# An expert layer behind masked attention: the overflow table cut into groups, full-height transposes, a longer warm-up and three drains

## The chip, the cores and the metric

The program runs on one core of a Trainium2 chip. The metric is the device time of one execution in microseconds. Before the change it is 853.19 us, the median of 3 runs (852.85 to 854.11). The profile shows one further execution, of 853.65 us.

## What is computed

The reference, cut to what matters (N = 2048 rows, D = 256, 8 heads, E = 16 experts with a hidden width of 1024, two experts per row):

```python
def gnn(x1, x2, v, adj):                      # 8 heads of 32
    scores = einsum('hnd,hmd->hnm', heads(x1) * SCALE, heads(x2))
    scores = where(adj > 0, scores, NEG_FILL)
    return merge(einsum('hnm,hmd->hnd', softmax(scores), heads(v)))

def ffn(x):
    w, idx = top_k(x @ Wg + bg, 2)
    w = softmax(w)                            # over the two chosen
    out = 0
    for e in range(16):
        h = gelu(x @ W1[e] + b1[e])
        out += combine(w, idx)[:, e] * (h @ W2[e] + b2[e])
    return out

x = x + gnn(layernorm(x), x2, v, adj)
x = x + ffn(layernorm(x))
```

## The kernel before

The kernel has two stages in one program. Each engine runs a list of instructions written out by hand, in order, and the engines meet at semaphores.

**Attention stage (to about 581 us).** It walks over 16 tiles of 128 rows. For the tiles before the last two, GpSimd and VectorE route the rows between other work; for the last two VectorE does it alone in the functions named `last_...`. Routing finds the two experts of each row, its place in the region of each expert, and scatters the normalised row with its id and weight into `slots_x` in DRAM (L404 to 413, an indirect transfer from GpSimd). `ahead` counts how many rows each expert has.

**Expert stage.** It handles 16 blocks, one per expert: blocks 0 and 1 are experts 0 and 1 with 320 rows each, the other 14 are sorted by how many rows they have and get widths of 320, 320, 312, 304, ... 264, 256 and then 256 (L1068). A block's rows come in pieces of 128, so blocks 0 to 10 have a third piece, of 64, 64, 64, 64, 56, 48, ... 8 rows, and blocks 11 to 15 have two pieces. What does not fit is the overflow: a table names up to 15 extra blocks, and behind the last block every engine reads from it how many extra blocks there are (`extras`, L1175).

In block s, in chunks c = 0 to 7 of the hidden width, TensorE (L1610 to 1620) does `up(s, c)`, six products of 128 columns by the block's width, and then `down(s-1, c-1)`, six products of the block before. Every product is done as three terms (high by high, high by low, low by high), so each operand is split in a high and a low part: ScalarE copies the high part (`up_high` L1238, `down_high` L1368, `x_high` L1375) and VectorE subtracts for the low one (`up_low` L1248, `down_low` L1506, `x_low` L1512, `split_hidden` L1518 and L1520). ScalarE also does the gelu of each chunk (L1382).

VectorE's order in a block is: hidden chunk c, behind chunks 1 and 2 the two splits of this block's second weights, behind chunks 3 and 5 the two splits of the next block's first weights, behind chunk 4 the next block's x. `up(s+1, 0)` on TensorE waits for both weight splits and x_low (L1569 and 1570). Behind chunk 3 of block 0, ahead of the split of block 1's first weights, stands `find_extras` (L1466): 29 small VectorE instructions on one partition, most of which wait for the one before. It makes the overflow table.

At chunk 4 TensorE transposes the rows of the next block (`transpose_rows`, L1558): for each of the two halves of D, one transpose for each piece, with as many rows as the piece has. Ahead of block 0, after the biases, it runs `keep_warm(8)`: 8 rounds of 8 products of 128 by 128 bf16 ones whose output is not used; then it waits for the rows of block 0.

SP's queue loads rows and weights in this order: behind the last value product and the last scatter, the rows of blocks 0 and 1; then for each s the first weights of block s+2, its rows (behind the read of block s's ids on GpSimd), its second weights.

GpSimd, in block s, scatters the output of block s-2 with an accumulating indirect transfer per piece (L1339, which waits for ScalarE's `y_sb`), waits for those transfers, and then reads ids and weights of block s (`read_meta`, L1327 and 1328). ScalarE's `add_weighted` and SP's row load of block s+2 wait for that read.

Of the kernel before, what the change touches and what calls it, by code (L numbers as in the profile page):

```python
# [15 lines left out]
def attention_stage(nc, ctx, shared, experts, x, adj, x2, v, wg, bg, x1, slots_x, first_rows, region):  # L16
    ident, ones, ahead, scattered = shared.ident, shared.ones, shared.ahead, shared.scattered
    t_done, s_done, pv_done, x1_out = shared.t_done, shared.s_done, shared.pv_done, shared.x1_out
    E = wg.shape[1]
# [4 lines left out]
    P = 128  # L24
    NT = N // P
# [226 lines left out]
    def gpsimd(pool):  # L252
# [166 lines left out]
        pool.wait_ge(last_id, 1)  # L419
        last_rows_of(NT - 2)  # L420
        last_scatter(NT - 2)
        last_rows_of(NT - 1)
        last_scatter(NT - 1)

# [617 lines left out]
    return Programs(sync, gpsimd, scalar, vector, tensor)  # L1042


FirstSteps = namedtuple("FirstSteps", "load_biases load_weights split_up_high split_up_low order_consts")


def expert_stage(nc, ctx, shared, x1, w1, b1, w2, b2, slots_x, block_rows, region):
# [5 lines left out]
    P = 128  # L1054
# [102 lines left out]

    const_step, const_ready = sem("const_step"), sem("const_ready")
    order_step, order_consts, turns_ready = sem("order_step"), sem("order_consts"), sem("turns_ready")
    step, table_ready, pool_waited = sem("step"), sem("table_ready"), sem("pool_waited2")  # L1160
    b_in, b_tr, b_ready = sem("b_in"), sem("b_tr"), sem("b_ready")
    w1_in, w2_in, sx_in = ([sem(f"{n}_in{i}") for i in range(2)] for n in ("w1", "w2", "sx"))
# [36 lines left out]
    def order_consts_made(pool):  # L1199
# [10 lines left out]
        pool.wait_ge(order_step, 2)  # L1210
        nc.gpsimd.tensor_tensor(out=key_off[:, :], in0=key_off[:, :], in1=turn[:, :], op=ALU.subtract).then_inc(order_consts, 1)

    def load_up(sp, e, i):
        sp.dma_start(w_raw[:, i, 0:W1C].rearrange("p (k h) -> p k h", k=DC),
                     w1_p[bass.ds(e, 1)].rearrange("a p k h -> p (a k) h")).then_inc(w1_in[i], 16)
# [37 lines left out]
    def sync(sp):  # L1253
        def load_rows(s, row, i):
            n = width(s) // P
            rest = width(s) - n * P
            sp.dma_start(x_in[:, i, 0:n, :], slots_x[bass.ds(row, n * P), :].rearrange("(c p) w -> p c w", p=P)
                         ).then_inc(sx_in[i], 16)
            if rest:
                sp.dma_start(x_in[0:rest, i, n, :], slots_x[bass.ds(row + n * P, rest), :]).then_inc(sx_in[i], 16)  # L1260

        sp.wait_ge(pv_done, 2 * NT)
        sp.wait_ge(scattered, 16 * TOPK * NT)
        load_rows(0, 0, 0)
        load_rows(1, region, 1)
        sp.wait_ge(turns_ready, 1)

        for s in range(E - 2):
            e = expert_of_block(sp, s + 2)
            sp.wait_ge(w1_lo, DC * s + DC)  # L1270
            sp.sem_inc(sp_waited, 1)
            load_up(sp, e, s % 2)
            sp.wait_ge(xt_done, DC * s + DC)
            sp.sem_inc(sp_waited, 1)
            sp.wait_ge(meta_done, s + 1)
            sp.sem_inc(sp_waited, 1)
            load_rows(s + 2, e * region, s % 2)
            sp.wait_ge(w2_lo, PIECES * s + PIECES)
            sp.sem_inc(sp_waited, 1)
            load_down(sp, e, s % 2)  # L1280

        def extra(j, s):
            e = expert_of(sp, j)
            row = sp.value_load(row_i[0:1, bass.ds(j, 1)], min_val=0, max_val=E * region - B)
            end = sp.value_load(region_end_i[0:1, bass.ds(e, 1)], min_val=0, max_val=E * region - B)
            n = B // P
            sp.dma_start(slots_x[bass.ds(end, n * P), :].rearrange("(c p) w -> p c w", p=P),
                         fill_row[:, :].unsqueeze(1).to_broadcast([P, n, WIDTH])).then_inc(filled, 16)
            sp.dma_start(slots_x[bass.ds(end + n * P, B - n * P), :], fill_row[0:B - n * P, :]).then_inc(filled, 16)
            load_up(sp, e, 0)  # L1290
            load_down(sp, e, 0)
            sp.wait_ge(filled, 32 * j + 32)
            load_rows(s, row, 0)

        extras(sp, extra)

    def gpsimd(pool):
# [48 lines left out]
        for s in range(E):  # L1346
            if s >= 2:
                scatter_block(s - 2)
            read_meta(s, s % 2, loads_to(s))
        scatter_block(E - 2)  # L1350
        scatter_block(E - 1)

# [88 lines left out]
    def vector(dve):  # L1441
# [21 lines left out]
            do(red(out=turn_fp[:, :], in_=chosen[:, :, :], axis=AX.X, op=ALU.add))  # L1463
            nc.vector.tensor_copy(turn_i[:, :], turn_fp[:, :]).then_inc(turns_ready, 1)

        def find_extras():  # L1466


            dve.wait_ge(const_ready, 1)
            do(tt(chosen[:, :, :], place[:, :].unsqueeze(2).to_broadcast([1, SORTED, SORTED]),  # L1470
                  turn[:, :].unsqueeze(1).to_broadcast([1, SORTED, SORTED]), ALU.is_equal))
            do(tt(chosen[:, :, :], chosen[:, :, :], room_of[:, :].unsqueeze(1).to_broadcast([1, SORTED, SORTED]), ALU.mult))
            nc.vector.memset(room[:, 0:FIXED], float(B))
            do(red(out=room[:, FIXED:E], in_=chosen[:, :, :], axis=AX.X, op=ALU.add))
            nc.vector.memset(room_step[:, E - 1:E], 0.0)
            do(tt(room_step[:, 0:E - 1], room[:, 1:E], room[:, 0:E - 1], ALU.subtract))
            do(tt(starts[:, :, :], starts[:, :, :], room[:, :].unsqueeze(2).to_broadcast([1, E, MOST]), ALU.add))
            do(nc.vector.tensor_copy(region_end_i[:, :], ahead[0:1, :]))
            do(tt(count_e[:, :], ahead[0:1, :], begin_e[:, :], ALU.subtract))
            do(tt(over[:, :, :], count_e[:, :].unsqueeze(2).to_broadcast([1, E, MOST]), starts[:, :, :], ALU.is_gt))  # L1480
            do(red(out=extra_e[:, :], in_=over[:, :, :], axis=AX.X, op=ALU.add))
            do(tt(tri_n[:, :, :], tri[:, :, :], extra_e[:, :].unsqueeze(1).to_broadcast([1, E, E]), ALU.mult))
            do(red(out=end_e[:, :], in_=tri_n[:, :, :], axis=AX.X, op=ALU.add))
            do(tt(ended[:, :, :], end_e[:, :].unsqueeze(1).to_broadcast([1, EXTRAS, E]), nth[:, :, :], ALU.is_le))
            do(red(out=expert_fp[:, :], in_=ended[:, :, :], axis=AX.X, op=ALU.add))
            do(tt(ended_n[:, :, :], ended[:, :, :], room_step[:, :].unsqueeze(1).to_broadcast([1, EXTRAS, E]), ALU.mult))
            do(red(out=room_fp[:, :], in_=ended_n[:, :, :], axis=AX.X, op=ALU.add))
            do(tt(room_fp[:, :], room_fp[:, :], room[:, 0:1].to_broadcast([1, EXTRAS]), ALU.add))
            do(tt(ended_n[:, :, :], ended[:, :, :], extra_e[:, :].unsqueeze(1).to_broadcast([1, EXTRAS, E]), ALU.mult))
            do(red(out=before_fp[:, :], in_=ended_n[:, :, :], axis=AX.X, op=ALU.add))  # L1490
            do(ts(expert_fp[:, :], expert_fp[:, :], float(E - 1), None, ALU.min))
            do(tt(before_fp[:, :], nth[:, :, 0], before_fp[:, :], ALU.subtract))
            do(ts(before_fp[:, :], before_fp[:, :], 0.0, float(MOST - 1), ALU.max, ALU.min))
            do(ts(before_fp[:, :], before_fp[:, :], float(B), None, ALU.mult))
            do(tt(before_fp[:, :], before_fp[:, :], room_fp[:, :], ALU.add))
            do(ts(row_fp[:, :], expert_fp[:, :], float(region), None, ALU.mult))
            do(tt(row_i[:, :], row_fp[:, :], before_fp[:, :], ALU.add))
            do(nc.vector.tensor_copy(expert_i[:, :], expert_fp[:, :]))
            nc.vector.tensor_copy(extras_i[:, :], end_e[:, E - 1:E]).then_inc(table_ready, 1)
# [28 lines left out]
        for s in range(E):  # L1528
            for c in range(HC):
                split_hidden(s, s % 2, c)  # L1530
                if c in (1, 2):
                    down_low(s, s % 2, c - 1)
                if c == 3 and s == 0:
                    find_extras()
                if c in (3, 5) and s < E - 1:
                    up_low(dve, s + 1, 1 - s % 2, c // 2 - 1)
                if c == 4 and s < E - 1:
                    x_low(s + 1, 1 - s % 2)
# [12 lines left out]
    def tensor(pe):  # L1551
# [6 lines left out]
        def transpose_rows(s, i, loaded):  # L1558
            pe.wait_ge(sx_in[i], loaded)
            wait(pe, x_lo, DC * s)  # L1560
            for k in range(DC):
                for q, (at, rows) in enumerate(pieces(s if isinstance(s, int) else E)):
                    last = nc.tensor.transpose(xt_ps[k][:, at:at + rows], x_in[0:rows, i, q, k * P:k * P + P],  # L1563
                                               ident2[0:rows, 0:rows])
                last.then_inc(xt_done, 1)

        def up(s, i, c):
# [36 lines left out]
        pe.wait_ge(b_in, 32)  # L1604
        nc.tensor.transpose(yT_ps[0][:, 0:E * HC], b1_nat[:, :], ident2[0:E * HC, 0:E * HC])
        nc.tensor.transpose(yT_ps[1][:, 0:E * DC], b2_nat[:, :], ident2[0:E * DC, 0:E * DC]).then_inc(b_tr, 1)
        keep_warm(8)
        transpose_rows(0, 0, loads_to(0))

        for s in range(E):  # L1610
# [22 lines left out]

        extras(pe, extra)

    return FirstSteps(load_biases, load_weights, split_up_high, split_up_low, order_consts_made), Programs(sync, gpsimd, scalar, vector, tensor)


def layer(nc, x, adj, x2, v, wg, bg, w1, b1, w2, b2, out):
# [75 lines left out]
```

## Time and profile before

| what | value |
|---|---|
| median of 3 runs | 853.19 us |
| profiled execution, its own time | 853.65 us |
| its span | 851.9 us |
| TensorE busy | 791.9 us (93%) |
| VectorE busy | 673.8 us (79%) |
| ScalarE busy | 657.7 us (77%) |
| GpSimd busy | 304.3 us (36%) |
| last products of TensorE in block 15 | 830.56 us to 836.33 us |
| last scatter issued | 841.78 us |

The busy times are sums over the whole span. The page also cuts the span into 40 slices of 21.3 us. TensorE has nine tenths or more in nearly all of them; the exceptions are the first two, the three from about 554 to 618 us, where the attention stage ends and the expert stage begins, and the last. The granted TensorE clock is full in nearly all slices and lower (0.7) in the two from 575 to 618 us and in the last. Times in the rows are microseconds from the start of the span; a mean in the rows is of one instruction.

### The profile page before, as it was taken

Reading aid. Unit: us, or ns where it says so; the run is one execution under the profiler, and the core shown is the slowest. Engines: PE = TensorE matmul, PEld = TensorE weight load, DVE = VectorE, ACT = ScalarE, POOL = GpSimd, SP = SyncE. Lnnn points to the kernel's source line nnn. Section 1 sums busy time; section 2 is a strip of 40 time slices with the busy share of each in tenths; the row PEclk is TensorE's granted clock in tenths of the full one; section 3 lists DMA queues with packets and bytes.
Section 4 is the critical chain, followed back from the end, with each engine's and each line's share of the span. In section 5 each row is a group of like instructions: output and inputs, shape, how many; then the busy total and the mean of one; then the engine's idle time right before and its main releaser. Section 6 shows DMA issues by size and latency. Waiting matters only on the chain. (4 is left out here: it accounts for less than half of the span.)

```text
span 851.9 us, 24434 instructions
## 1 busy us (share of the span) xinstructions
PE 791.9 (93%) x8846; PEld 690.6 (81%) x8846; DVE 673.8 (79%) x1488; ACT 657.7 (77%) x1047; POOL 304.3 (36%) x673
## 2 busy tenths in 40 slices
PE   5799999999999999999999999975499999999992
PEld 4578888888888888888888888864499999999992
DVE  6888888888888888888888888864877677787870
ACT  5499998998899899899989889951366676768751
POOL 6211225335334244344254252233005334354342
PEclk9899999999999999999999999997799999999997
DMA  9921202112012022022021020063245566677621
GB/s 292 274 61 28 45 2 58 36 24 57 27 34 57 21 39 58 14 47 58 3 57 41 20 57 27 2 229 120 58 160 139 145 185 182 175 201 234 180 43 21
DMA packets 54645, 74.76 MB, mean 88 GB/s; under 512 B 4732, under 2 KB 47356, under 8 KB 54524
## 3 DMA queue, kind: packets, MB, share of 16 engines
q1 hardware_dynamic: 45372, 56.34, 20.9%
q0 software_dynamic: 9152, 16.85, 12.0%
q8 instruction: 71, 1.16, 0.6%
q14 instruction: 50, 0.41, 0.2%
HBM read 65.68 MB, written 16.37 MB: 96 GB/s over the span
## 5 line engine op out<-in xcount | busy, mean ns | idle before, releaser
L907 PE MATMUL ps<-ident,scores 128*128 128x128 f32 x2048 | 275.6, 278 | 2.8 <-DVE probsT L820 1.4
L907 PEld LDWEIGHTS ps<-ident,scores 128*128 128x128 f32 x2048 | 227.0, 141 | 53.5 <-ACT probsT L498 20.4
L498 ACT COPY probsT<-ps 128x512 f32<-128x512 f32 x384 | 212.4, 588 | 59.5 <-PE ps L907 59.5
L472 ACT ACTIVATE scores<-scores,row_min 128x2048 f32<-128x2048 f32 x127 | 256.1, 2017 | 1.6 <-DVE row_min L705 1.6
L705 DVE CUSTOM_DVE_ANT_0 scores<-ps,mask,row_min 128x1024 f32<-128x1024 f32 x128 | 164.3, 1284 | 31.3 <-DVE row_min L683 20.8
L683 DVE CUSTOM_DVE_ANT_0 scores<-ps,mask 128x1024 f32<-128x1024 f32 x128 | 156.5, 1223 | 35.8 <-PE ps L890 32.9
L890 PE MATMUL ps<-keysT,queriesT 96*128 96x512 f32 x512 | 156.0, 422 | 5.7 <-issue 2.4
L926 PE MATMUL ps<-probsT,values 128*32 128x128 f32 x4096 | 137.9, 276 | 0.8 <-DVE outT L827 0.8
L1339 POOL DMA_INDIRECT out<-y_sb,ids x43 | 77.9, 1811 | 136.0 <-ACT y_sb L1399 123.2
L926 PEld LDWEIGHTS ps<-probsT,values 128*32 128x32 f32 x4096 | 104.2, 109 | 21.8 <-issue 21.8
L1382 ACT ACTIVATE hid<-ps,b1T 128x256 f32<-128x256 f32 (+8 forms) x128 | 64.2, 502 | 53.7 <-PE ps L1575 37.1
L890 PEld LDWEIGHTS ps<-keysT,queriesT 96*128 96x128 f32 x512 | 86.1, 191 | 23.6 <-DVE row_min L705 8.7
L820 DVE COPY probsT<-ps 128x512 f32<-128x512 f32 x128 | 88.4, 690 | 2.8 <-PE ps L907 2.0
L1575 PE MATMUL ps<-xT_hi,w_hi 128*128 128x256 f32 (+8 forms) x256 | 78.8, 308 | 11.8 <-DVE w_lo L1248 10.7
L1575 PE MATMUL ps<-xT_lo,w_hi 128*128 128x256 f32 (+8 forms) x256 | 76.8, 300 | 0.0
L1590 PE MATMUL ps<-hT_hi,w_hi 128*128 128x256 f32 (+8 forms) x256 | 76.7, 300 | 0.0
L1575 PE MATMUL ps<-xT_hi,w_lo 128*128 128x256 f32 (+8 forms) x256 | 76.7, 300 | 0.0
L1518 DVE CAST hT_hi<-hid 128x256 fp32r<-128x256 f32 (+8 forms) x128 | 39.6, 309 | 46.4 <-ACT hid L1382 46.4
L1590 PE MATMUL ps<-hT_hi,w_lo 128*128 128x256 f32 (+8 forms) x256 | 75.5, 295 | 0.0
L1590 PE MATMUL ps<-hT_lo,w_hi 128*128 128x256 f32 (+8 forms) x256 | 75.4, 294 | 0.0
L1520 DVE TENSOR_TENSOR hT_lo<-hid,hT_hi 128x256 fp32r<-128x256 f32 (+8 forms) x128 | 58.5, 457 | 4.4
L1575 PEld LDWEIGHTS ps<-xT_hi,w_hi 128*128 128x128 f32 x256 | 49.4, 193 | 13.0 <-DVE w_lo L1248 10.9
(226 smaller groups left out, 1072.0 us busy)
## 6 DMA issues: line engine op xcount, KB each, us to landing
w_raw<-in_L_ffn_W SPq DMA_DIRECT2D x32, 1024.0 KB, 6.9
mask<-in_adj POOLq DMA_DIRECT2D x16, 512.0 KB, 6.3
slots_x<-probsT SPq DMA_DIRECT2D x16, 260.0 KB, 7.3
x_in_sb<-slots_x SPq DMA_DIRECT2D x16, 260.0 KB, 2.9
scores<-in_L_gnn_x SPq DMA_DIRECT2D x4, 512.0 KB, 7.7
x_q<-in_x SPq DMA_DIRECT2D x16, 128.0 KB, 2.2
probsT<-in_x SPq DMA_DIRECT2D x1, 2048.0 KB, 14.6
values<-in_L_gnn_v SPq DMA_DIRECT2D x1, 2048.0 KB, 18.5
```

The lines of the kernel that those rows point to most:

```text
L472: nc.scalar.activation(buf, buf, ACT.Exp, bias=row_min[:, 1, g % 4:g % 4 + 1], scale=-1.0, accum_out=row_sum[:, bass.ds(t * H + g, 1)]).th ...
L498: nc.scalar.copy(probsT[:, g, BPG * grp:BPG * grp + BPG, :], t_ps[grp % 2][:, :].rearrange("p (c n) -> p c n", n=P)).then_inc(act_ev, 1)
L683: nc.vector.tensor_tensor_reduce(out=scores[:, h % SM, 0:HALF], in0=s_ps[0][:, :], in1=masks[odd][:, 0:HALF], scale=1.0, scalar=3e38, op0= ...
L705: nc.vector.tensor_tensor_reduce(out=scores[:, h % SM, HALF:N], in0=s_ps[1][:, :], in1=masks[odd][:, HALF:N], scale=1.0, scalar=row_min[:, ...
L820: nc.vector.tensor_copy(out=probsT[:, g, BPG * grp:BPG * grp + BPG, :], in_=t_ps[grp % 2][:, :].rearrange("p (c n) -> p c n", n=P)).then_i ...
L890: last = nc.tensor.matmul(s_ps[half][:, c * BANK:c * BANK + BANK], queriesT[:, h, :], keysT[:, h, m:m + BANK], start=True, stop=True)
L907: last = nc.tensor.transpose(t_ps[grp % 2][:, i * P:i * P + P], scores[:, h % SM, m:m + P], ident[:, :])
L926: last = nc.tensor.matmul(o_ps[DH * i:DH * i + DH, 0:P], values[:, c, h * DH:h * DH + DH], probsT[:, h, c, :], start=c == 0, stop=c == NT - 1,
L1339: pool.indirect_dma_start(out=x1[:, :], out_offset=bass.IndirectOffsetOnAxis(ap=ids[0:rows, i, q:q + 1], axis=0), in_=y_sb[0:rows, i, q, : ...
L1382: nc.scalar.activation(hid[:, c % 2, 0:n], h_ps[c % 2][:, 0:n], ACT.Gelu, bias=b1T[:, bass.ds(HC * e + c, 1)]).then_inc(gelu_done, 1)
L1575: last = nc.tensor.matmul(h_ps[c % 2][:, 0:columns(s)], w[:, i, at:at + P], x[:, i, k, 0:columns(s)], start=t == 0, stop=t == len(terms) - 1)
L1590: last = nc.tensor.matmul(yT_ps[k][:, 0:columns(s)], w[:, i, at:at + P], x[:, i, c, 0:columns(s)], start=c == 0 and t == 0, stop=c == HC - ...
```

## The change

- `find_extras` is cut into eight functions with the same instructions in the same order. They run behind hidden chunk 0 of blocks 2 to 9, one in each, in place of all behind chunk 3 of block 0.
- `transpose_rows` transposes 128 rows of every piece, also where the piece has fewer. So that the rows behind a short piece hold numbers, GpSimd sets the third pieces of `x_in` to zero once (`clear_rows`), after the last value product, between the scatters of the last two tiles; SP waits for that before it loads the first rows.
- `keep_warm` runs 13 rounds in place of 8.
- GpSimd runs a `drain` behind `read_meta` of blocks 2, 8 and 14.

```diff
@@ attention stage, gpsimd
         last_rows_of(NT - 2)
         last_scatter(NT - 2)
+        experts.clear_rows(pool)
         last_rows_of(NT - 1)
         last_scatter(NT - 1)
@@ expert stage
+    def clear_rows(pool):
+        pool.wait_ge(pv_done, 2 * NT)
+        nc.gpsimd.memset(x_in[:, :, Q - 1, :], 0.0).then_inc(rows_clear, 1)
@@ sync
         sp.wait_ge(pv_done, 2 * NT)
+        sp.wait_ge(rows_clear, 1)
         sp.wait_ge(scattered, 16 * TOPK * NT)
@@ gpsimd
             read_meta(s, s % 2, loads_to(s))
+            if s in (2, 8, 14):
+                nc.gpsimd.drain()
@@ vector
-        def find_extras():
+        def rooms_of_experts():
             dve.wait_ge(const_ready, 1)
             do(tt(chosen[:, :, :], place[:, :].unsqueeze(2).to_broadcast([1, SORTED, SORTED]),
...
+        def room_steps():
+        def count_extras():
+        def order_extras():
+        def experts_of_extras():
             do(tt(ended[:, :, :], end_e[:, :].unsqueeze(1).to_broadcast([1, EXTRAS, E]), nth[:, :, :], ALU.is_le))
             do(red(out=expert_fp[:, :], in_=ended[:, :, :], axis=AX.X, op=ALU.add))
             do(tt(ended_n[:, :, :], ended[:, :, :], room_step[:, :].unsqueeze(1).to_broadcast([1, EXTRAS, E]), ALU.mult))
+        def rooms_of_extras():
+        def turns_of_extras():
+        def rows_of_extras():
...
                 split_hidden(s, s % 2, c)
                 if c in (1, 2):
                     down_low(s, s % 2, c - 1)
-                if c == 3 and s == 0:
-                    find_extras()
+                if c == 0 and s == 2:
+                    rooms_of_experts()
...
+                if c == 0 and s == 9:
+                    rows_of_extras()
@@ tensor, transpose_rows
-                for q, (at, rows) in enumerate(pieces(s if isinstance(s, int) else E)):
-                    last = nc.tensor.transpose(xt_ps[k][:, at:at + rows], x_in[0:rows, i, q, k * P:k * P + P],
-                                               ident2[0:rows, 0:rows])
+                for q, (at, _) in enumerate(pieces(s if isinstance(s, int) else E)):
+                    last = nc.tensor.transpose(xt_ps[k][:, at:at + P], x_in[:, i, q, k * P:k * P + P], ident2[:, :])
                 last.then_inc(xt_done, 1)
@@ tensor
-        keep_warm(8)
+        keep_warm(13)
         transpose_rows(0, 0, loads_to(0))
```

## Rows read from the trace of the kernel before

**Rows 1.** The chain that ended last: start us, us, engine and line.

```profile
615.36 3.46 PE ps L1575 x12
...
632.32 1.76 PE ps L1575 x12
...
753.64 1.46 PE ps L1575 x12
```

**Rows 2.** Timeline, block 0 to block 1: start us, us, instruction, idle before and releaser.

```profile
602.78 0.34 DVE L1470 TENSOR_TENSOR chosen<-place,turn 1x196 f32<-1x196 f32 x1
...
603.38 1.04 ACT L1238 CAST w_hi<-w_raw 128x1024 fp32r<-128x1024 f32 x1
...
606.24 0.40 DVE L1484 TENSOR_TENSOR ended<-end_e,nth 1x240 f32<-1x240 f32 x1
...
607.52 0.39 DVE L1487 TENSOR_REDUCE room_fp<-ended_n 1x15 f32<-1x240 f32 x1
...
610.64 1.20 DVE L1248 TENSOR_TENSOR w_lo<-w_raw,w_hi 128x1024 fp32r<-128x1024 f32 x1
...
615.36 0.64 PE L1575 MATMUL ps<-xT_hi,w_hi 128*128 128x320 f32 x1 [10.67 <-DVE w_lo L1248]
```

**Rows 3.** Stretches: us, busy of each engine (instructions), then clock, DMA share, GB/s.

```profile
590.00:591.00 1.00, 0.00 (x0) 0.00 (x0) 0.00 (x0) 0.00 (x0) 0.00 (x0) 1.00 0.68 124
591.00:592.00 1.00, 0.87 (x4) 0.43 (x4) 0.00 (x0) 0.00 (x0) 0.56 (x4) 0.63 0.65 224
...
604.00:605.00 1.00, 0.69 (x5) 0.42 (x3) 0.86 (x6) 0.42 (x1) 0.00 (x0) 1.00 0.76 231
...
608.00:609.00 1.00, 0.00 (x0) 0.00 (x0) 0.90 (x3) 0.00 (x0) 0.00 (x0) 0.66 0.00 0
...
780.00:800.00 20.00, 20.00 (x171) 19.96 (x170) 16.24 (x33) 16.60 (x33) 8.43 (x7) 1.00 0.75 229
```

**Rows 4.** Timeline, warm-up loop to the first gelu.

```profile
581.79 4.99 PE L1556 MATMUL ps<-ones 128*128 128x128 bf16 x64
...
591.13 1.82 PE L1563 MATMUL ps<-ident,x_in_sb 128*128 128x128 f32 x6 [4.35 <-DMA x_in_sb<-slots_x]
...
596.13 0.53 ACT L1382 ACTIVATE hid<-ps,b1T 128x320 f32<-128x320 f32 x1 [2.73 <-PE ps L1575]
```

**Rows 5.** Timeline of TensorE at the transposes of blocks 2, 10 and 11.

```profile
624.82 1.16 PE L1563 MATMUL ps<-ident,x_in_sb 128*128 128x128 f32 x6
...
626.15 0.31 PE L1575 MATMUL ps<-xT_lo,w_hi 128*128 128x320 f32 x1
...
747.02 1.06 PE L1563 MATMUL ps<-ident,x_in_sb 128*128 128x128 f32 x6
...
748.23 0.29 PE L1575 MATMUL ps<-xT_lo,w_hi 128*128 128x272 f32 x1
...
760.83 0.60 PE L1563 MATMUL ps<-ident,x_in_sb 128*128 128x128 f32 x4
...
761.39 0.28 PE L1575 MATMUL ps<-xT_lo,w_hi 128*128 128x264 f32 x1
```

**Rows 6.** VectorE: waits of 618 to 836 us (total, times, longest); timeline of block 9.

```profile
DVE hT_hi L1518 <- ACT hid L1382: 43.0, 51, 1.9
...
750.62 1.23 DVE L1248 TENSOR_TENSOR w_lo<-w_raw,w_hi 128x1024 fp32r<-128x1024 f32 x1 [0.16 <-ACT w_hi L1238]
```

**Rows 7.** Timeline of GpSimd around the memset's place and behind the three drains' places.

```profile
578.78 0.19 POOL L399 CAST q_nat<-last_row_id 128x2 int32<-128x2 f32 x1 [3.84 <-DVE last_small L770]
...
585.95 0.33 POOL L1299 MEMSET fill_row<- 128x260 f32 x1
...
654.34 2.25 POOL L1339 DMA_INDIRECT out<-y_sb,ids  x1 [7.44 <-ACT y_sb L1399]
...
745.18 2.41 POOL L1339 DMA_INDIRECT out<-y_sb,ids  x1 [5.53 <-ACT y_sb L1399]
...
822.12 2.62 POOL L1339 DMA_INDIRECT out<-y_sb,ids  x1 [5.18 <-ACT y_sb L1399]
```

More of the change, by code:

```diff
@@ L1042, in attention_stage @@
     return Programs(sync, gpsimd, scalar, vector, tensor)
-FirstSteps = namedtuple("FirstSteps", "load_biases load_weights split_up_high split_up_low order_consts")
+FirstSteps = namedtuple("FirstSteps", "load_biases load_weights split_up_high split_up_low order_consts clear_rows")
 def expert_stage(nc, ctx, shared, x1, w1, b1, w2, b2, slots_x, block_rows, region):
@@ L1159, in expert_stage @@
     order_step, order_consts, turns_ready = sem("order_step"), sem("order_consts"), sem("turns_ready")
+    rows_clear = sem("rows_clear")
     step, table_ready, pool_waited = sem("step"), sem("table_ready"), sem("pool_waited2")
@@ L1532, in vector @@
                     down_low(s, s % 2, c - 1)
-                if c == 3 and s == 0:
-                    find_extras()
+                if c == 0 and s == 2:
+                    rooms_of_experts()
+                if c == 0 and s == 3:
+                    room_steps()
+                if c == 0 and s == 4:
+                    count_extras()
+                if c == 0 and s == 5:
+                    order_extras()
+                if c == 0 and s == 6:
+                    experts_of_extras()
+                if c == 0 and s == 7:
+                    rooms_of_extras()
+                if c == 0 and s == 8:
+                    turns_of_extras()
+                if c == 0 and s == 9:
+                    rows_of_extras()
                 if c in (3, 5) and s < E - 1:
@@ L1634, in tensor @@
         extras(pe, extra)
-    return FirstSteps(load_biases, load_weights, split_up_high, split_up_low, order_consts_made), Programs(sync, gpsimd, scalar, vector, tensor)
+    return FirstSteps(load_biases, load_weights, split_up_high, split_up_low, order_consts_made, clear_rows), Programs(sync, gpsimd, scalar, vector, tensor)
 def layer(nc, x, adj, x2, v, wg, bg, w1, b1, w2, b2, out):
```

## The prediction

> **What bounds the kernel now.** I read the table of stretches first, then the chain of waits, then the timeline at the two places where they disagree with a busy TensorE. The expert stage begins near 581 us and TensorE works until about 836 us. From 618 us on its stretches are full (20.00 of 20 us, clock 1.00 [rows 3]), so every microsecond taken out of TensorE's own stream there comes off the end. The last scatters behind it (about 15 us) are not touched by the change.
>
> Two stretches ahead of that are not full. The large one: TensorE ends block 0's up products at 604.69 (busy 0.69 us of the stretch 604 to 605 [rows 3]) and starts block 1 at 615.36, idle 10.67 us "<-DVE w_lo L1248" [rows 2]. Just ahead of those weight splits, VectorE does nothing but the overflow table, from L1470 at 602.78 until the first split can start at 610.64 [rows 2]: 7.86 us on one partition. While TensorE idles its clock falls (0.66 in the stretch 608 to 609 [rows 3]), and block 1 opens at 1.2 GHz: twelve matmuls take 3.46 us, where block 2's take 1.76 us [rows 1]. The small one: the warm-up loop ends at 586.78, TensorE idles 4.35 us for block 0's rows, and the clock falls as they land (1.00 in 590 to 591, 0.63 in 591 to 592) [rows 3, 4]. So the first transposes and the first up products run at half clock too.
>
> **The change part by part.** Durations are those of the profiled execution: 853.65 us by its own time, of which 851.9 are the span. The median of the runs shown is 853.19, 0.46 less.
>
> *The table, out of block 0.* The 7.86 us stood between two instructions of the same in-order engine, and TensorE waited for the second. Without it the first split needs only its w_hi, of which ScalarE begins even the second at 603.38 [rows 2], so it starts at 602.78. What is late next is the same VectorE chain: from 610.64 to the start of TensorE at 615.36 it takes 4.72 us for both splits, two hidden chunks and x_low. TensorE then still idles, from 604.69 to about 607.5 (about 3 us). Gain 7.86 us.
>
> *The clock of block 1.* With an idle of 3 us in place of 10.67 I expect the clock to stay up. What rows show: it fell only 3.6 us after TensorE went idle at 604.69 (0.66 of 608 to 609 means a fall at about 608.3), and 4.5 us after 586.78 [rows 3, 4]. Gain 3.46 − 1.76 = 1.70 us [rows 1]; the other end is 0.
>
> *The table, in blocks 2 to 9.* Eight groups, the longest 1.28 us (experts_of_extras, L1484 at 606.24 to L1487 at 607.52 [rows 2]); no group issues a DMA. Each stands behind the first hidden chunk, ahead of the second. VectorE has room: between 618 and 836 us it waited 43.0 us for ScalarE's gelu in 51 places [rows 6]. What could be exposed is the second weight split, which the next block's first up product needs. In block 9, the narrowest with a group, that split runs 750.62 to 751.85 [rows 6] and block 10 starts at 753.64 [rows 1]: 1.79 us of cover, against a group of about 1.1 us, part of which goes into waits on the way. Cost 0; with the cover gone, at most the whole table, 7.86 us. Its result is first read by all engines behind the last block; block 9 ends at 753.64 [rows 1], some 80 us ahead of that.
>
> *Transposes of 128 rows.* Blocks 0 to 10 have a third piece of 64, 64, 64, 64, 56, ... 8 rows. With a third piece of 64 rows, six transposes stand between 624.82 and the second following up product at 626.15: 1.33 us, less one step of 0.147 (1.76/12 [rows 1]) is 1.18 us. With 8 rows: 747.02 to 748.23, 1.21 less 0.13 is 1.08. With none, four take 760.83 to 761.39, 0.56 less 0.12 is 0.44, so 0.11 each [rows 5]. Two small transposes thus cost 0.74 or 0.64 us, where two full ones cost 0.22. Six of a kind should take 0.66: 0.52 saved at 64 rows, 0.42 at 8, about 0.48 on average. Nine of these blocks (2 to 10) have their transposes in TensorE-bound time: 9 × 0.48 = 4.3 us. The other end: if the extra is tied to the third piece itself and not to its fewer rows, only the added columns count. From 8 to 64 rows two transposes grow by 0.10 us for 112 columns, 0.9 ns each; 1,600 columns in those nine blocks cost 1.4 us. I take the gain, since the four equal transposes are the row nearest to six equal ones.
>
> The Trainium skill ("TensorE: Matmul & The Clock Gate", Back-to-back issue gap) speaks against this part: spacing grows with columns, 60 cycles up to 64 and 134 at 128, so padding would cost, an estimate of 74 cycles at 2.4 GHz or 0.03 us for each of 18 transposes, +0.6 us. The trace disagrees as far as it shows: the smaller ones are the dearer ones.
>
> *Longer warm-up.* Five more rounds are 40 matmuls; at the loop's mean, 4.99/64 = 0.078 us [rows 4], they take at most 3.1 us and end by 589.9, before the rows land at 591.13, so nothing waits for them. The idle of 4.35 us shrinks to 1.2 to 2.2 us. If the clock then holds, block 0's six transposes take 0.66 in place of 1.82 us; of this about 0.8 us reaches the first up product, since ScalarE and VectorE between them have their own steps. The first six products lose half of the 1.70 us, 0.85, before the first gelu at 596.13 [rows 4]. Behind it ScalarE and VectorE set the pace and all moves along. Gain 1.65 us; the other end is the equal transposes at half clock alone, about 0.5 us.
>
> *Clearing and its wait.* The memset covers 520 elements; 260 took 0.33 us [rows 7], so at most 0.66 us. GpSimd stands idle there for 3.84 us, up to 578.78, waiting for VectorE [rows 7]; the wait for the last value product is over by then, and queued behind it are only the last tile's rows. SP's extra wait has the row loads and every later weight load behind it, but the wait that follows it, for the last scatter, can't end before the rows that GpSimd begins at 578.78. Cost 0; if the memset holds up VectorE's chain beside it, at most 0.66 us.
>
> The Trainium skill ("SBUF — State Buffer", two separate sides) gives VectorE and GpSimd one port pair held for a whole instruction. By it the sum would be up to 0.66 us worse, which is inside the range; no row here shows a memset doing so.
>
> *The drains.* No row shows one. Behind each stand the scatter of block s−1, then the next read of ids, for which SP's row load waits. GpSimd's idle at these three places is 7.44, 5.53 and 5.18 us, for ScalarE's y_sb [rows 7]. Bounds: 0, and anything up to 5.18 us that still costs nothing. I take 0.
>
> **Sum.** 7.86 + 1.70 + 4.3 + 1.65 = 15.5 us. The profiled time becomes 838.15, the median 837.7. I give 838.0.
>
> **The rivals.**
>
> *The clock falls in spite of it.* For: after 586.78 and after 604.69 it fell within 3.6 to 4.5 us, and the new idles plus the sparse work around them come close [rows 3, 4]. Against: both new idles are shorter than any after which it fell. First place lost: 838.0 + 1.15 = 839.2. Second lost: 839.7. Both: 840.9. This is also the case in which the longer warm-up doesn't do what it says.
>
> *Full-row transposes don't save.* The gain of 4.3 turns into 1.4 lost: 843.7. Against it stands the missing stall in blocks with four equal ones [rows 5].
>
> *The table moves onto TensorE's path in blocks 2 to 9.* TensorE's blocks get shorter by 0.5 us, and VectorE fuller. If every group lands in full: 838.0 + 7.9 = 845.9. Against: 1.79 us of cover where it is least [rows 1, 6].
>
> *The drains hold GpSimd (slower than before).* If a drain waits for more than GpSimd's own instructions, scatters and then the rows of the block after next come late. It costs from 5.18 us at block 14 on; leaving all other cover aside, three drains eat the 15.5 us when 3 D = 7.44 + 5.53 + 5.18 + 15.5, D = 11.2 us. At 12 us each it is 838.0 + 17.9 = 855.9. For: no drain has a row. Against: the id reads just ahead have already waited for earlier scatters, so nothing long is outstanding, and the longest wait in the rows there is 7.44 us, for data.
>
> **How the numbers follow.** Forecast 0.62, clock 0.20, transposes 0.07, table 0.08, drains 0.03. The range 836.3 to 842.3 takes in the first two, down to 1.7 us below for terms undersized by a tenth, and partial forms of the next two; outside stay whole losses. About 0.2% (1.7 us) can be told from no change. Every case but the last is faster by more: faster 0.96, same 0.01, slower 0.03.
>
> **What would show it.** Right: no one-partition VectorE instructions between blocks 0 and 1; TensorE's idle before block 1 near 3 us; its twelve products there near 1.8 us; six equal transposes near 0.66 us with no gap between weight loads; clock 1.00 from the warm-up into block 0; GpSimd's scatters still released by y_sb. Wrong: TensorE idle at block starts 3 to 10, released by VectorE; a gap before the third transposes that stays; GpSimd's scatters late behind a drain. An end that moves by less than 11 us would refute the sum.

## The result and the profile after

The changed kernel takes 833.77 us (median of 4 runs, 833.28 to 834.22) where the kernel before, run beside it, takes 853.12 us (4 runs). The ratio is 0.9771, with a 95% interval of 0.9754 to 0.9788: faster, and by more than forecast, below the low end of the range. The profiled execution of the changed kernel took 834.22 us, 832.5 of them its span, 19.4 less than before.

From the page of the changed kernel's profile: span, busy sums, and the granted clock of TensorE in 40 slices.

```profile
span 832.5 us, 24528 instructions
PE 789.3 (95%) x8886; PEld 692.7 (83%) x8886; DVE 672.1 (81%) x1488; ACT 656.8 (79%) x1047; POOL 301.2 (36%) x674
PEclk9899999999999999999999999998889999999998
```

TensorE's busy sum fell by only 2.6 us; most of the 19.4 us was idle time. The chain of the changed kernel (start us, us, engine and line) shows where it went, against [rows 1]:

```profile
605.04 3.56 PE ps L1610 x12
608.60 1.60 PE ps L1625 x6
610.20 1.25 PE ps L1610 x6
...
622.67 1.76 PE ps L1610 x12
...
803.42 1.44 PE ps L1610 x12
...
817.06 5.77 PE ps L1625 x48
...
827.74 1.56 POOL out L1347
```

And the same two places in the chain of the kernel before, the start of block 15 and the last products and scatter:

```profile
816.93 1.44 PE ps L1575 x12
...
830.56 5.77 PE ps L1590 x48
...
841.78 1.56 POOL out L1339
```

| stretch | before | after | difference |
|---|---|---|---|
| to the start of block 1 | 615.36 | 605.04 | -10.32 |
| block 1 | 16.96 | 17.63 | +0.67 |
| blocks 2 to 14 | 184.61 | 180.75 | -3.86 |
| block 15 to the end of the span | 34.97 | 29.08 | -5.89 |

The last line is the one that the prediction doesn't have. TensorE's part of it is the same length (block 15's start to the start of its last products is 13.63 and 13.64 us); from there to the end it is 21.34 before and 15.44 after.

Start of the expert stage, against [rows 4, 2]. Timeline of the changed kernel:

```profile
581.56 8.55 PE L1592 MATMUL ps<-ones 128*128 128x128 bf16 x104
590.50 0.88 PE L1599 MATMUL ps<-ident,x_in_sb 128*128 128x128 f32 x6 [0.38 <-DMA x_in_sb<-slots_x]
593.82 0.53 ACT L1392 ACTIVATE hid<-ps,b1T 128x320 f32<-128x320 f32 x1 [1.98 <-PE ps L1610]
596.51 1.22 DVE L1528 TENSOR_TENSOR w_lo<-w_raw,w_hi 128x1024 fp32r<-128x1024 f32 x1
600.31 1.22 DVE L1255 TENSOR_TENSOR w_lo<-w_raw,w_hi 128x1024 fp32r<-128x1024 f32 x1
605.04 0.63 PE L1610 MATMUL ps<-xT_hi,w_hi 128*128 128x320 f32 x1 [2.82 <-DVE w_lo L1255]
```

Before, the first second-weight split of block 0 stood here:

```profile
598.98 1.22 DVE L1506 TENSOR_TENSOR w_lo<-w_raw,w_hi 128x1024 fp32r<-128x1024 f32 x1
```

The first split for block 1 (L1255) now stands 3.80 us behind the first second-weight split of block 0 (L1528), with no table between; before, 11.66 us (598.98 to 610.64 [rows 2]). TensorE idles 2.82 us before block 1, and block 1 opens at half clock all the same. Stretches of the changed kernel (columns as in [rows 3]):

```profile
590.00:591.00 1.00, 0.62 (x8) 0.51 (x6) 0.00 (x0) 0.00 (x0) 0.28 (x3) 1.00 0.84 220
...
604.00:605.00 1.00, 0.00 (x0) 0.00 (x0) 1.00 (x2) 0.47 (x1) 0.00 (x0) 0.54 0.45 142
...
610.00:611.00 1.00, 1.00 (x6) 1.00 (x6) 1.00 (x2) 0.10 (x1) 0.00 (x0) 0.55 0.56 187
611.00:612.00 1.00, 1.00 (x9) 1.00 (x8) 0.19 (x1) 0.51 (x1) 0.00 (x0) 1.00 0.02 2
```

The clock (the third number from the end of a row) falls at about 604.1 us, inside the idle, and is full again only from about 610.9 on. Twenty-four products take 3.56 + 1.60 + 1.25 = 6.41 us; at full clock (0.147 each) they take 3.52, so 2.9 us are lost.

The transposes ahead of block 2, to be read beside the first two rows of [rows 5]; TensorE and then its weight loads:

```profile
615.68 0.82 PE L1599 MATMUL ps<-ident,x_in_sb 128*128 128x128 f32 x6
...
616.49 0.31 PE L1610 MATMUL ps<-xT_lo,w_hi 128*128 128x320 f32 x1
```

```profile
615.54 0.72 PEld L1599 LDWEIGHTS ps<-ident,x_in_sb 128*128 128x128 f32 x6
```

0.81 us from start to start, less one step of 0.147, is 0.66 us where it was 1.18; the six weight loads are one unbroken group.

VectorE, against [rows 6]: its waits for the gelu (total, times, longest).

```profile
DVE hT_hi L1540 <- ACT hid L1392: 34.4, 37, 1.9
```

The end. One instruction is behind most of it: at the end of the program each engine runs a DRAIN. Kernel before: GpSimd's last scatter but one in the timeline, and then the line of the program's end on GpSimd's queue (count, shortest/median/longest ns, first and last start us):

```profile
839.91 1.57 POOL L1339 DMA_INDIRECT out<-y_sb,ids  x1 [4.55 <-issue]
```

```profile
L1650 POOLq DRAIN  x1: 5875/5875/5875, 845.8 to 845.8; - x1
```

The changed kernel, first the three added drains, then its last one:

```profile
L1359 POOLq DRAIN  x3: 2079/2257/4866, 636.8 to 802.0; - x3
L1685 POOLq DRAIN  x1: 549/549/549, 831.7 to 831.7; - x1
```

The last one is 5.33 us shorter, and nothing but the final semaphores follows it. The three added ones take 9.2 us together, in GpSimd's idle time: the scatters behind them still wait for `y_sb`, not for the drain (timeline of GpSimd in the changed kernel: the clearing, the scatters behind the first and the third drain, and the last but one; [rows 7] has the rows of before).

```profile
574.72 0.55 POOL L1218 MEMSET x_in_sb<- 128x520 f32 x1
...
644.15 2.46 POOL L1347 DMA_INDIRECT out<-y_sb,ids  x1 [6.77 <-ACT y_sb L1409]
...
808.62 2.61 POOL L1347 DMA_INDIRECT out<-y_sb,ids  x1 [5.90 <-ACT y_sb L1409]
...
825.87 1.57 POOL L1347 DMA_INDIRECT out<-y_sb,ids  x1 [4.03 <-ACT y_sb L1409]
```

### The profile page after: what moved, and what is told of

Read it like the earlier page. It is cut to its first block and busy times, and to the rows that moved or that the text cites. A ratio compares the mean times of both kernels' runs of the same rounds, so it can differ in the third digit from the quotient of the medians.

```text
span 832.5 us, 24528 instructions
## 1 busy us (share of the span) xinstructions
PE 789.3 (95%) x8886; PEld 692.7 (83%) x8886; DVE 672.1 (81%) x1488; ACT 656.8 (79%) x1047; POOL 301.2 (36%) x674
## 5 line engine op out<-in xcount | busy, mean ns | idle before, releaser
L1347 POOL DMA_INDIRECT out<-y_sb,ids x43 | 75.2, 1748 | 126.3 <-ACT y_sb L1409 118.1
```

The source lines that it names most:

```text
L1347: pool.indirect_dma_start(out=x1[:, :], out_offset=bass.IndirectOffsetOnAxis(ap=ids[0:rows, i, q:q + 1], axis=0), in_=y_sb[0:rows, i, q, : ...
```

## The experiments

Three questions: do the drains cause the shorter end, why did block 1 stay slow, and what is each part worth by itself. Ratios are to the kernel before.

**The drains.** `d1_drains_only`: the kernel before with the three drains. `d2_no_drains`: the changed kernel without them.

```diff
             read_meta(s, s % 2, loads_to(s))
+            if s in (2, 8, 14):
+                nc.gpsimd.drain()
```

> The kernel before with the three GpSimd drains and nothing else of the change. Backlog theory: the drain that ends the program on GpSimd (5.88 us before, 0.55 us after the change) works off what indirect transfers left behind since the last drain, and the three added ones do the rest in idle time. Then the end drain falls to about 0.55 us and the time by 5.3 us, to 847.9 of 853.2. Rival: the drains do nothing, and the shorter tail came from the later table or from where the code lies; then 853.2 and an end drain of 5.9 us. My prediction had put the drains at 0.

> The changed kernel without its three drains. Backlog theory: the end drain is 5.9 us again and the time 833.8 + 5.3 = 839.1. Rival (the tail is shorter for another reason): 833.8, end drain 0.55 us.

Measured: d1 847.11 us (846.82 to 847.99), ratio 0.9931 (0.9915 to 0.9948), 5.7 less than the 852.85 beside it. d2 839.91 us (838.98 to 840.35), ratio 0.9842 (0.9826 to 0.9859), 6.1 more than the changed kernel. GpSimd's drains in d1 (three added, the last), and the last of d2:

```profile
L1351 POOLq DRAIN  x3: 1682/2296/5039, 645.2 to 815.7; - x3
...
L1652 POOLq DRAIN  x1: 549/549/549, 844.4 to 844.4; - x1
```

```profile
L1683 POOLq DRAIN  x1: 5875/5875/5875, 832.0 to 832.0; - x1
```

The drains alone give the whole of the shorter end, with and without the other parts. All kernels here without added drains end with one of 5875 ns on GpSimd.

`d3_one_drain` keeps only the drain behind block 14; `d4_drain_each` has one ahead of the expert blocks and one behind every block from 2 on.

```diff
-            if s in (2, 8, 14):
+            if s in (14,):
```

```diff
         pool.wait_ge(x1_out, 16 * NT)
+        nc.gpsimd.drain()
...
-            if s in (2, 8, 14):
+            if s >= 2:
                 nc.gpsimd.drain()
```

> The changed kernel with the drain behind block 14 alone. Backlog theory, amount by transfers: that drain has 85 of the 91 transfers behind it and takes 5.5 to 5.9 us, a little over GpSimd's idle time there (5.2 us before), the end drain stays at 0.55 us, and the time is 833.8 to 834.5. Rival (each drain takes a fixed piece, so three are needed): the end drain is 2.5 us or more and the time 836 or more.

> The changed kernel with a drain ahead of the expert blocks and one behind the id reads of each of blocks 2 to 15. Backlog theory, by transfers: the first drain takes 4.5 us or more, those behind blocks 2 to 15 some 0.1 us for each of the two or three transfers since the last, so 0.2 to 0.5 us, and the end drain (4 transfers) 0.4 us. Rival (a drain's time goes by the time since the last one or is fixed): the later drains take 2 us each, as those behind blocks 8 and 14 did (2.26 and 2.08 us). Time 833.5 to 834 by the first, since all stand in idle time.

Measured: d3 833.53 us (833.39 to 833.64), ratio 0.9769 (0.9753 to 0.9785); d4 833.85 us, one run. Neither differs from the changed kernel. d3's drain and the scatter behind it:

```profile
L1359 POOLq DRAIN  x1: 7391/7391/7391, 802.4 to 802.4; - x1
```

```profile
810.89 1.56 POOL L1347 DMA_INDIRECT out<-y_sb,ids  x1 [8.14 <-issue]
```

d4's drains, ahead of the blocks, behind them, and the last:

```profile
L1321 POOLq DRAIN  x1: 3994/3994/3994, 587.9 to 587.9; - x1
...
L1360 POOLq DRAIN  x14: 518/757/999, 636.5 to 815.4; - x14
...
L1686 POOLq DRAIN  x1: 386/386/386, 831.5 to 831.5; - x1
```

So one drain is enough; d3's last one takes 0.55 us. In d3 it is no longer covered: the scatter behind it starts at 810.89 instead of 808.62, and the profile names nothing else that it waited for, but there is room behind it as well, and the end does not move. The lengths fit neither theory: d3's drain took 7.39 us where 5.5 to 5.9 were expected, d4's first 3.99 where it was 4.5 or more, and d4's others 0.52 to 1.0 us, above the 0.2 to 0.5 that a count of transfers gave and below the rival's 2.

**The clock of block 1.** `g1_warm_gap`: the changed kernel, with 40 products of 128 by 128 ones (output not used) between block 0's last up product and block 1. They fill the idle and change nothing else.

```diff
+            if s == 0:
+                for _ in range(40):
+                    nc.tensor.matmul(yb_ps[0][:, 0:P], shared.ones[:, :], shared.ones[:, :], start=True, stop=True)
             if s >= 1:
                 down(s - 1, 1 - s % 2, HC - 1)
```

> The changed kernel with 40 idle products of 128 columns of ones on TensorE between its last up product of block 0 (602.22) and its wait for block 1 (over at 605.04); at the warm-up's pace at full clock, about 0.05 us each, they take 1.9 to 2.5 us and fit the idle of 2.82 us. My theory after the result: the clock that fell at 604.1 in that idle, and stayed at half until 611.0, costs 2.9 us (block 1's first 24 products took 6.41 us in place of 3.52). Kept busy, it stays up: 833.8 - 2.9 = 830.9. Rival (the clock goes by something other than this idle, or the filling delays block 1): 833.8 or more.

Measured: 831.87 us (831.19 to 832.61), ratio 0.9746 (0.973 to 0.9763), 1.9 less than the changed kernel. Its timeline, and one stretch:

```profile
602.53 2.41 PE L1656 MATMUL ps<-ones 128*128 128x128 bf16 x40
605.52 0.41 PE L1610 MATMUL ps<-xT_hi,w_hi 128*128 128x320 f32 x1 [0.58 <-DVE w_lo L1255]
```

```profile
604.00:605.00 1.00, 0.94 (x17) 0.76 (x14) 1.00 (x2) 0.53 (x1) 0.00 (x0) 1.00 0.97 326
```

The clock stays 1.00 where it was 0.54, and block 1's first twelve products take 2.04 us by the chain, not 3.56. So it was the empty idle that let the clock fall. The nearest comparison is d2: there, as in g1, the clock had also fallen in block 0, the idle of 2.83 us stayed empty, and the clock fell at 606.0. Of the 2.9 us, 0.5 went into block 1 starting that much later in this execution (605.52): its block 0 ran at half clock from 592 to beyond 595, which the added products do not touch.

`w1_warm_only`: the kernel before with the longer warm-up alone.

```diff
-        keep_warm(8)
+        keep_warm(13)
```

> The kernel before with 13 warm-up rounds and nothing else. My prediction: 1.65 us, of which 0.5 belongs to the transposes, so 1.2 to 1.65: 851.5 to 852.0. From the trace after the change (the first weight split of block 0 came 2.47 us earlier, of which 0.2 was there before the expert stage and 0.4 was the rows landing earlier): 1.5 to 2.0 us, 851.2 to 851.7. Rival: the start of block 0 is hidden behind VectorE's chain with the whole table: 853.2.

Measured: 852.69 us (851.66 to 853.35, 10 runs), ratio 0.999 (0.9981 to 1.0), 0.5 less: a third of the 1.65 forecast, and hardly to be told from no change. The profiled execution is the slowest of the ten. Its chain, and a stretch of its block 0:

```profile
609.23 1.13 DVE w_lo L1248
...
613.87 3.57 PE ps L1575 x12
...
632.07 1.76 PE ps L1575 x12
```

```profile
592.00:593.00 1.00, 0.33 (x1) 0.36 (x2) 0.49 (x1) 0.00 (x1) 0.55 (x4) 0.74 0.45 184
```

Block 1 starts 1.49 us earlier (613.87, before 615.36 [rows 2]), but 0.80 of that is not the warm-up's: the rows landed at 590.33, before at 591.13 [rows 4], and in d1, t1, x1 and x3, which have 8 rounds, at 590.09 to 590.31. In block 0 the clock fell all the same. Block 1 then takes 18.20 us instead of 16.96: it runs longer at half clock and gives 1.24 us back. From the landing of the rows to the start of block 2 this execution took 41.74 us, the kernel before 41.19, so its trace shows no gain of the warm-up; what the faster of the ten runs did is not recorded.

**The table alone.** `t1_table_only`: the kernel before with the eight groups in blocks 2 to 9 (the diff is that of the change).

> The kernel before with the table in eight groups and nothing else. My prediction: 7.86 us for the table, and 1.70 us if the clock holds over an idle of 3 us ahead of block 1: 843.6. From the trace after the change, where the clock fell in that idle (block 1 opened at 1.2 GHz and lost 2.9 us against full speed, 1.2 more than before): 853.2 - 7.86 = 845.3, or 846.5 with the longer slow stretch. If the groups cost TensorE time in blocks 2 to 9, up to 853; the lengths of those blocks (15.95, 15.91, 15.83, 15.50, 15.15, 14.71, 14.25, 14.02 us before) would then grow by about 1 us each.

Measured: 844.99 us (842.68 to 845.36), ratio 0.9894 (0.9877 to 0.991), 8.2 less. Its chain:

```profile
606.77 3.38 PE ps L1607 x12
...
623.84 1.76 PE ps L1607 x12
...
639.79 1.76 PE ps L1607 x12
```

Block 2 takes 15.95 us with the first group in it, as before without one; blocks 3 to 9 also agree with before to 0.01 us. The groups cost nothing. TensorE idled 2.82 us before block 1 here too, and the clock fell again, but only at 607.0, when block 1 had begun: its first 24 products lost 1.8 us, not 2.9. That fits a time near the 845.3 of the expectation rather than the 846.5. One of the four runs is 2.3 us below the median; what its clock did is not recorded.

**The transposes.** `x1_transposes_only`: full-height transposes and the clearing alone (the diff is that of the change). `x3_short_last`: the kernel before, in which the short third pieces of both halves come last, after the four full ones. The same six transposes, with one stretch of short pieces instead of two.

```diff
+            whole = [(k, part) for k in range(DC) for part in parts[0:2]]
+            short = [(k, part) for k in range(DC) for part in parts[2:]]
...
+            for k, (q, (at, rows)) in whole + short:
```

> The kernel before with full-height transposes (and the clearing they need) and nothing else. My prediction: 4.3 us from blocks 2 to 10, and about 0.3 us at block 0: 848.6 to 848.9. The trace after the change has block lengths shorter by 0.35 to 0.55 us in blocks 2 to 9, 3.85 in sum, and 0.5 in block 1: 848.8. Rival (padding only adds columns): 854.6.

> The kernel before with the short third pieces of both halves of D transposed behind the four full ones, so that TensorE goes from 128 rows to fewer and back once in a block and not twice. If the 0.64 to 0.74 us that two short transposes took against 0.22 for two full ones belong to the switch of height, about half of the excess goes: six transposes near 0.9 in place of 1.18 us at 64 rows, and 2.2 us in all, 851.0. If they belong to each short transpose by itself, nothing changes: 853.2.

Measured: x1 848.98 us (848.05 to 849.67), ratio 0.9949 (0.9932 to 0.9966), 4.3 less. x3 851.14 us, one run, 2.1 less. TensorE in x3 ahead of block 2:

```profile
624.80 0.86 PE L1566 MATMUL ps<-ident,x_in_sb 128*128 128x128 f32 x6
...
625.84 0.31 PE L1579 MATMUL ps<-xT_lo,w_hi 128*128 128x320 f32 x1
```

1.04 less 0.147 is 0.89 us: about halfway between 1.18 and 0.66. In this execution the cost hangs on how often the height changes, some 0.26 us for each stretch of short pieces, and not on the number of short pieces.

**A faster version.** What now stands between blocks 0 and 1 is ScalarE's and VectorE's splits. `b1_early_splits` moves four of them on each engine, for block 1's first and block 0's second weights, ahead of block 0's x, where both engines wait for the rows.

```diff
         nc.scalar.activation(warm[:, :], ident2[:, 0:1], ACT.Gelu)
+        for k in range(DC):
+            up_high(act, 1, 1, k, 0)
+        for piece in range(2):
+            down_high(0, 0, piece, 0)
         x_high(0, 0)
...
+        for k in range(DC):
+            up_low(dve, 1, 1, k)
+        for piece in range(PIECES):
+            down_low(0, 0, piece)
         x_low(0, 0)
...
```

> The changed kernel with four weight splits moved on ScalarE and VectorE: block 1's first weights and block 0's second weights are split while both engines wait for block 0's rows (ScalarE idle 9.44 us up to 591.08, VectorE 5.52 us up to 591.54), not between the hidden chunks of block 0. My theory: what is late ahead of block 1 is VectorE's chain, 4.7 us of it splits. Four splits of 1.15 us leave it, TensorE goes from block 0 to block 1 with little or no idle (start near 600.4 in place of 605.04), and the clock has no reason to fall: 833.8 - 4.6 - 2.9 = 826.3. If block 1 then waits for x_low or the hidden chunks instead, less of it: 828 to 831. Rival (TensorE's start of block 1 is held by transfers of weights): 833 or more.

Measured: 826.93 us (826.54 to 827.45), ratio 0.969 (0.9674 to 0.9706), 6.8 less than the changed kernel. Its chain:

```profile
592.36 4.74 PE ps L1618 x30
597.10 0.66 PE ps L1607 x6
597.75 4.47 PE ps L1618 x30
```

TensorE runs through from block 0 into block 1 with no idle, and in this execution the clock is 1.00 from block 0's rows to the end of block 1.

## Why the prediction was wrong, and where it was right

The gains of the table and of the transposes came as predicted. The sum came out 3.9 us too high (838.15 against 834.22 for the profiled execution), because of a gain that it did not look for, and in spite of a clock term that failed the other way.

- **The drains: the step that failed.** The prediction has "Bounds: 0, and anything up to 5.18 us that still costs nothing. I take 0", and ahead of it "the last scatters behind it (about 15 us) are not touched by the change". Both bounds are of a cost; a gain was not excluded by any reason, only not considered. The runs show -5.7 us (d1) and -6.1 us (d2). "No row shows one" held only of the rows that it had read: the program's own last DRAIN, 5875 ns, is in the trace of the kernel before, within the 8.6 us between the end of the last scatter's issue (843.34) and the end of the span, which the prediction did not take apart. Of the tail's 5.89 us, 5.33 are this instruction; and 0.5 lie in the issue of the last scatter but one, ahead of which GpSimd idles 4.55 us before and 4.03 after; d1 has 4.03 too, and d2 4.55, so it goes with the drains, by a way that stays open.
- **The clock of block 1: failed as well, the other way.** "With an idle of 3 us in place of 10.67 I expect the clock to stay up", gain 1.70. The idle was 2.82 us and the clock fell in it; block 1 lost 2.9 us where it had lost 1.70 before [rows 1], so the term is -1.2 in place of +1.70. It fell 1.9 us after TensorE had stopped at 602.22; the rows that the step leaned on had 3.6 and 4.5 [rows 3, 4], so the time from stop to fall differs from place to place. This is the rival "the clock falls in spite of it" in its second place. The clock fell in every profiled execution with an empty idle of 2.8 us there (the changed kernel, d2, d3, d4, t1); the first 24 products of block 1 lost 2.9 us in the changed kernel and d3, and 1.8 in d2 and t1.
- **The table out of block 0: right.** 11.66 us from the second-weight split to the first split for block 1 became 3.80: -7.86, and t1 alone -8.2. No cost in blocks 2 to 9: t1's blocks keep their length. The groups went into VectorE's waits for the gelu, which are 34.4 us in 37 places where [rows 6] has 43.0 in 51.
- **The transposes: right.** 0.66 us for six as forecast; -3.86 us in blocks 2 to 14 and -0.53 in block 1 (what is left of its +0.67 beside the clock's 1.20) is 4.4 against 4.3. The Trainium skill ("TensorE: Matmul & The Clock Gate", Back-to-back issue gap) makes wider transposes dearer, by an estimate 0.6 us in all. x1 does not agree: it gained 4.3.
- **The warm-up: oversized, and it keeps the clock in some executions only.** 1.65 us forecast; alone it gave 0.5 (w1). In the profiled execution it looks larger: block 0's first second-weight split came 2.47 us earlier (598.98 to 596.51). Of this 0.63 is the rows landing sooner (590.50, before 591.13 [rows 4]), which is not the warm-up's; the rest is 1.84. The clock is 1.00 when they land, and here it stays up through block 0. Of the seven profiled executions with 13 rounds it did so in four (the changed kernel, d3, d4, b1); in d2, g1 and w1 it fell at about 592, which is the rival "the clock falls in spite of it" in its first place. The stretch of d2:

```profile
592.00:593.00 1.00, 0.57 (x2) 0.60 (x3) 0.28 (x1) 0.00 (x0) 0.55 (x4) 0.69 0.56 184
```

  From the landing of the rows to block 1 it took 14.54 us where the clock held (the changed kernel, d3, d4) and 15.48 in d2. But d2 then lost less in block 1: to the start of block 2 it took 32.03 us, the changed kernel 32.17. In these executions, as in w1, what was won in block 0 was lost again at the next idle, so this term and that of block 1's clock belong together; why the later fall is the cheaper one stays open.
- **The clearing: right.** The memset took 0.55 us, in time in which GpSimd had waited for VectorE; VectorE's two instructions beside it are as long as before (0.18 and 0.35 us).

The sum as it came out, in the one pair of profiled executions: 7.86 - 1.20 + 4.39 + 2.46 + 5.89 = 19.4; the 2.46 is what came sooner ahead of block 1 beside the table, the rows' 0.63 included. Without the drains the forecast would have stood: d2's 839.91 is inside the range of 836.3 to 842.3, and its profiled execution lost the clock in both places of the rival, for which the prediction has 840.9. That the number comes so near is partly luck: the loss is not the two fixed prices of that rival, but falls 1.8 us in block 1 there and 2.9 in the changed kernel. The rival with the drains on the other side, GpSimd held for more than 11.2 us by each, did not come near: the longest drain in any run was 7.39 us.

## What to carry to other kernels

Take the whole tail apart, up to the end of the span, before a part of a change is priced at nothing: an engine's last DRAIN may stand there, and a drain put earlier, into that engine's idle time, takes work out of it. Give each unknown edit a bound on the gain side too. Do not count on the clock across an idle of a few us at the start of a stage: fill it, or better, move the work that causes it to where the engines wait anyway. Do not judge a warm-up by one execution, nor at the block that it serves: follow it to the end of the program.

## What was not expected of the hardware

- GpSimd's DRAIN was mostly longer the more transfers GpSimd had issued since the one before. At the end of the program it took 0.39 us after 4 (d4), 0.55 after 6 and 5.88 after 91. Ahead of the end it took 0.5 to 1.0 after two or three (d4), 1.7 to 2.3 after 16 to 18, 4.0 after 48 (d4), 4.7 to 5.0 after 51 and 7.39 after 85 (d3). It isn't in proportion, and place counts. What the drain works off, the transfers themselves or something else that GpSimd did meanwhile, stays open. The Trainium skill ("VectorE: DVE Perf Modes", The DRAIN you can't avoid) gives the drains that stand ahead of and behind a program as constant, about 12 ns on all five engines. Whether the drains here, which the trace books to the program's own line, are of that kind is not shown. SyncE's 7 and VectorE's 17 ns are near that; ScalarE's 80 ns is not, and least of all GpSimd's 5875 ns.
- A stretch of shorter transposes among full ones costs TensorE some 0.26 us on top (0.89 us for six with one such stretch, 1.18 with two, 0.66 with none), more than a full transpose itself takes (0.11 us).
- TensorE's clock fell inside an idle of 2.82 us (granted clock 0.54 in 604 to 605), and it then stayed at the lower level for some 6.8 us with TensorE at work again from 605.04. In d2 and t1, with the same idle, it fell only when TensorE had begun again (0.51 in 606 to 607 and in 607 to 608), and cost 1.1 us less.
